# Dispatch maximum subtracted on TensorE on every even step, scores issued in one group, and another opening

## The diff under test

On every even step from 16 on (56 of the 128), VectorE writes the negated maximum as float32r, TensorE adds it to the logits in their PSUM bank by a matmul of the identity with a broadcast of it, and ScalarE takes the exponential out of PSUM; VectorE's subtraction of these steps goes, and the bank is released by the exponential. The eight score matmuls of a window, before in two groups of four on steps 1 and 2, are one group on step 1 in another order. In the opening TensorE runs 36 matmuls on a mask ahead of the first transposes and 5 behind them, ScalarE and VectorE make the first inverse root (a square root, a reciprocal), and ScalarE loads the table of the exponential after the first splits. The statistics of the later token tiles come a step or two earlier, and VectorE takes up GpSimd's inverse roots two steps behind the variances, where it was one. The first three quarters' slots are transposed one or two steps earlier.

```diff
--- before.py
+++ after.py
@@ -52,7 +52,7 @@
 HIGHEST = 3e38
 CLIP_LOW, CLIP_HIGH = -33000.0, 65000.0
 
-LN_BATCHES = {8: range(OWN, 4 * OWN), 18: range(4 * OWN, NTT)}
+LN_BATCHES = {6: range(OWN, 4 * OWN), 17: range(4 * OWN, NTT)}
 X_STEP = {g: N0 - 5 + OWN * (g - 1) for g in range(1, NXG)}
 C_WINDOW = [4 + 2 * t for t in range(OWN)]
 
@@ -83,11 +83,11 @@
 
 
 def via_pool(n):
-
-
-
-
     return n % 2 == 1 and n < E_STEP and (n - 1) % (2 * WIN) != 2 * WIN - 2
+
+
+def via_pe(n):
+    return n % 2 == 0 and n >= N0
 
 
 def copies(n):
@@ -98,13 +98,18 @@
     return sum(via_pool(k) for k in range(n))
 
 
+def pe_steps(n):
+    return sum(via_pe(k) for k in range(n))
+
+
 def dve_steps(n):
-    return n - pool_steps(n)
+    return n - pool_steps(n) - pe_steps(n)
 
 
 LAST_STEP = STEPS + LAG
 FULL_AT = [N0 + (j + 1) * (NTT - OWN) - 1 for j in range(NQ)]
 SLOTS_A = NQ - 1
+SLOT_STEP = [N0 + (j + 1) * (NTT - OWN) + k for j, k in enumerate((5, 6, 5))]
 FIRST_SLOTS, LAST_SLOTS = range(QT * SLOTS_A), range(QT * SLOTS_A, NST)
 E_STEP = FULL_AT[SLOTS_A - 1] + LAG + 3
 TANH_STEPS = [(E_STEP + 2 * c + 1, E_STEP + 2 * c + 2) for c in range(SLOTS_A)]
@@ -113,7 +118,7 @@
 MIX_BESIDE = {E_STEP + 10: 4, STEPS - 2: 1, STEPS - 1: 1, STEPS: 1}
 PHI_STEP = {1: 1, 2: 3, 3: 6}
 PHI_SUB_STEP = {1: 0, 2: 2, 3: 5}
-STATS_STEP = {**{n: range(OWN * (n - 3), OWN * (n - 2)) for n in (4, 5, 6)},
+STATS_STEP = {**{n: range(OWN * (n - 2), OWN * (n - 1)) for n in (3, 4, 5)},
               **{n: range(4 * OWN + 2 * (n - 9), 4 * OWN + 2 * (n - 8)) for n in range(9, 17)}}
 
 
...
@@ -173,6 +179,7 @@
 
         disp = sb("disp", [P, R, BK])
         gmax, dsum, dinv = (sb(n, [P, R, EB]) for n in ("gmax", "dsum", "dinv"))
+        gneg = sb("gneg", [P, 4, EB], F32R)
         slots = sb("slots", [P, NS_])
         xres = slots[:, 0:PT]
         comb = sb("comb", [P, OWN, NS_])
...
@@ -374,10 +382,10 @@
                     if at in C_NORM:
                         combine_piece(t, C_NORM.index(at), csum, c_inv, ALU.mult, c_norm)
 
-            nc.gpsimd.memset(ident[:], 0.0).then_inc(s_const, 1)
+            nc.gpsimd.memset(ident, 0.0).then_inc(s_const, 1)
             nc.gpsimd.memset(mask[:], 0.0).then_inc(s_const, 1)
             pool.wait_ge(s_const, 2)
-            nc.gpsimd.affine_select(out=ident[:], in_=ident[:], compare_op=ALU.not_equal, fill=1.0, base=0,
+            nc.gpsimd.affine_select(out=ident_r[:], in_=ident, compare_op=ALU.not_equal, fill=1.0, base=0,
                                     pattern=[[-1, P]], channel_multiplier=1).then_inc(s_const, 1)
 
             nc.gpsimd.affine_select(out=mask[:, P:S], in_=mask[:, P:S], compare_op=ALU.is_ge, fill=MASKED, base=0,
@@ -391,7 +399,7 @@
             pool.wait_ge(ones_set, 2)
             nc.gpsimd.memset(power[:], -0.5).then_inc(power_set, 1)
             pool.wait_ge(power_set, 1)
-            inverse_roots(range(OWN), ln, 1, ln_pow)
+            pool.wait_ge(ln, NLN)
             subtract_last_row(0)
             split_projections(0)
             for n in range(LAST_STEP):
...
@@ -442,11 +450,20 @@
 
                     if copied(n - 2):
                         pe.wait_ge(lg_copy, copies(n - 1))
+                    elif via_pe(n - 2):
+                        pe.wait_ge(d_exp, n - 1)
                     else:
                         pe.wait_ge(d_sub, dve_steps(n - 1))
                 cols = slice(t * P, (t + 1) * P)
                 product3(pe, bank(n), xT[0][:, cols], xT[1][:, cols], phiT[0][:, quarter(j)], phiT[1][:, quarter(j)]
                          ).then_inc(lg_mm, 1)
+
+            def shift(n):
+                if n < STEPS and via_pe(n):
+                    pe.wait_ge(g_done, n + 1)
+                    pe.matmul(by_expert(bank(n)), ident_r[:],
+                              gneg[:, n // 2 % 4, :].unsqueeze(2).to_broadcast([P, EB, NP_]), start=False, stop=True,
+                              skip_group_check=True).then_inc(shifted, 1)
 
             def dispatch(n):
                 if not 0 <= n < STEPS:
@@ -460,9 +477,9 @@
                 pe.matmul(ps_x[:, 0, :], xn[:, t, :], disp[:, n % R, :], start=opens(n), stop=closes(n)
                           ).then_inc(xt_mm, 1)
 
-            def scores(v, part):
+            def scores(v):
                 u, b = v // 2, v % 2
-                if b == 0 and part == 0:
+                if b == 0:
                     pe.wait_ge(qk_out, G * (u + 1))
 
                 def head(i, tile):
@@ -476,21 +493,19 @@
                     return pe.matmul(to, queries, keys, start=(i, tile) in ((0, 1), (1, 0), (1, 1)), stop=True,
                                      skip_group_check=True)
 
-                if part == 0:
-                    take_bank(1, (max_done, 2 * G * v + 2))
-                    head(0, 1)
-                    take_bank(0, (max_done, 2 * G * v + 8))
-                    head(1, 0)
-                    head(2, 1).then_inc(s_mm[1], 1)
-                    head(3, 0).then_inc(odd_half, 1)
-                else:
-                    take_bank(2, (max_done, 2 * G * v + 4))
-                    head(1, 1)
-
-                    pe.wait_ge(odd_half, v + 1)
-                    head(0, 0)
-                    head(3, 1).then_inc(s_mm[2], 1)
-                    head(2, 0).then_inc(s_mm[0], 1)
+                take_bank(1, (max_done, 2 * G * v + 2))
+                head(0, 1)
+                take_bank(0, (max_done, 2 * G * v + 8))
+                head(1, 0)
+                head(3, 0).then_inc(odd_half, 1)
+                head(2, 1).then_inc(s_mm[1], 1)
+                take_bank(2, (max_done, 2 * G * v + 4))
+                head(1, 1)
+                head(3, 1).then_inc(s_mm[2], 1)
+
+                pe.wait_ge(odd_half, v + 1)
+                head(0, 0)
+                head(2, 0).then_inc(s_mm[0], 1)
 
             def transpose_probabilities(v, order):
                 pe.wait_ge(norm0_done, v + 1)
...
@@ -595,8 +610,8 @@
                 u = w_ // 2
                 if i == 0 and 1 <= w_ <= NV:
                     transpose_probabilities(w_ - 1, T_ORDER[(w_ - 1) % 2])
-                if i in (1, 2) and w_ < NV:
-                    scores(w_, i - 1)
+                if i == 1 and w_ < NV:
+                    scores(w_)
                 if i == 3 and 1 <= w_ < NV:
                     output(w_ - 1)
                 if w_ % 2 == 0:
@@ -615,8 +630,15 @@
                         j = C_OUT.index(at)
                         transpose_combine(t, j, C_BANK[j])
 
+            def warm_up(count):
+                for _ in range(count):
+                    pe.matmul(ps_out[:, 0, :].rearrange("p (a b) -> p a b", a=2), mask[:, 0:P],
+                              mask[:].unsqueeze(1).to_broadcast([P, 2, S]), start=True, stop=True)
+
             pe.wait_ge(s_const, 4)
+            warm_up(36)
             transpose_tokens(0, 0)
+            warm_up(5)
             for i, k in enumerate((1, 2)):
                 project(0, i, k)
             logits(0)
@@ -633,7 +655,7 @@
                     if n == X_STEP[g]:
                         transpose_tokens(g, x_bank(g))
                 for j in range(SLOTS_A):
-                    if n == FULL_AT[j] + LAG + 3:
+                    if n == SLOT_STEP[j]:
                         transpose_slots(j, 2)
                     if n == HIDDEN_STEP[j]:
                         transpose_hidden(j, 2)
@@ -643,6 +665,7 @@
                 dispatch(n - LAG)
                 if n + 1 < STEPS:
                     logits(n + 1)
+                shift(n)
                 if n == 0:
                     project(0, 3, 1)
 
@@ -702,12 +725,19 @@
 
             def dispatch_exp(n):
                 if 0 <= n < STEPS:
-                    if via_pool(n):
+                    part = disp[:, n % R, :]
+                    if via_pe(n):
+                        act.wait_ge(shifted, pe_steps(n + 1))
+
+                        wait(act, xt_mm, n - R + 1)
+                        src = bank(n)
+                    elif via_pool(n):
                         act.wait_ge(p_sub, pool_steps(n + 1))
+                        src = part
                     else:
                         act.wait_ge(d_sub, dve_steps(n + 1))
-                    part = disp[:, n % R, :]
-                    nc.scalar.activation(part, part, ACT.Exp).then_inc(d_exp, 1)
+                        src = part
+                    nc.scalar.activation(part, src, ACT.Exp).then_inc(d_exp, 1)
 
             def keep_slots(n):
 
@@ -824,15 +854,20 @@
             act.dma_start(phi_raw[:, quarter(0)], phi_tb[:, quarter(0)]).then_inc(phi_in[0], 16)
             act.dma_start(phi_last[:, quarter(0)], phi_end[quarter(0)].partition_broadcast(P)).then_inc(phi_in[0], 16)
             act.wait_ge(warm, 1)
-            nc.scalar.activation(spare[:], spare[:], ACT.Exp)
+            nc.scalar.activation(spare[:], spare[:], ACT.Sqrt)
+            act.wait_ge(ln, 1)
+            nc.scalar.activation(root[:], var[:, 0:OWN], ACT.Sqrt).then_inc(ln_root, 1)
```

(40 more changed lines are left out.)

## What the kernel has to compute

```python
def reference(x, Wq, Wk, Wv, Wo, lq1, lk1, lq2, lk2, phi_w, phi_b, expert_w, expert_b):   # x: 16 x 256 x 128
    xn = _layernorm(x, axis=-1)
    return x + attn(xn, ...) + ffn(xn, phi_w, phi_b, expert_w, expert_b)

def attn(x, ...):            # 16 heads of 64, two causal softmaxes of each head, 256 tokens a sequence
    lam = exp(lq1 . lk1) - exp(lq2 . lk2) + 0.8
    o = softmax(mask(q1 k1' / 8)) @ v1 - lam * softmax(mask(q2 k2' / 8)) @ v2
    return (0.2 * o) @ Wo

def ffn(x, phi_w, phi_b, expert_w, expert_b):      # 64 experts of 32 slots: 2048 columns
    logits = (x @ phi_w.T + phi_b).reshape(t, z, 64, 32)
    D = softmax(logits, axis=3)          # dispatch: over the 32 slots of one expert
    C = softmax(logits, axis=2)          # combine: over the 64 experts
    X = einsum('tznp,tzd->npd', D, x)    # summed over all 4096 tokens
    X = tanh(normalise(clip(X, -33000.0, 65000.0)))
    Y = einsum('npd,ndH->npH', X, expert_w) + expert_b[:, None, :]
    return einsum('tznp,npH->tzH', C, Y)
```

## The kernel as it stood

| | before |
|---|---|
| time, median of 2 runs | 421.43 us (419.9 and 422.95) |
| the profiled execution: its time, the span of its slowest core | 419.59 us, 417.7 us |
| span of the eight cores | 413.6 to 417.7 us |
| busy: PE, DVE, POOL, ACT | 372.5, 341.6, 284.6, 286.5 us (89, 82, 68, 69%) |
| PE matmuls of 512 float32r columns in the opening (19.12 to 20.40 us) | one each 0.43 us |
| granted clock 20 to 40 us, 40 to 62 us, 100 to 300 us | 0.83, 0.85, 1.00 |
| POOL inverse root of the first batch, at 9.97 us | 1.03 us |
| chain that ended last, by engine | PE 35%, DVE 26%, ACT 16%, issue 11%, POOL 8% |

### Its profile

The page is one execution under the profiler, slowest core; times in us unless marked ns, Lnnn a source line. Parts: engine busy times, 40 slices in busy tenths (PEclk is TensorE's granted clock), DMA queues, the critical chain, the costliest instruction groups (busy, mean ns, idle before and its releaser), DMA issues.

```text
span 417.7 us, 6494 instructions; the slowest of 8 cores (413.6 to 417.7 us)
## 1 busy us (share of the span) xinstructions
PE 372.5 (89%) x1848; PEld 235.4 (56%) x1848; DVE 341.6 (82%) x880; ACT 286.5 (69%) x750; POOL 284.6 (68%) x266
## 2 busy tenths in 40 slices
PE   0578858989998999699999999999999899999986
PEld 0445435555665756466666656666657466566533
DVE  1479886987989899989998999989878788769831
ACT  1478558869797978559768977696959469535620
POOL 2439764658677987979699969898888554334420
PEclk9996969999999999999999999999999899999999
DMA  7880500000100010000100010002000000400000
GB/s 173 272 161 1 235 11 0 3 0 2 44 1 2 0 46 0 1 2 1 46 1 2 0 45 2 0 2 69 2 2 2 0 1 2 163 39 2 1 0 27
DMA packets 6062, 14.20 MB, mean 34 GB/s; under 512 B 510, under 2 KB 2814, under 8 KB 5388
## 3 DMA queue, kind: packets, MB, share of 16 engines
q1 hardware_dynamic: 5740, 13.27, 10.5%
q10 hardware_dynamic: 288, 0.52, 0.6%
HBM read 13.50 MB, written 0.26 MB: 33 GB/s over the span
## 4 chain that ended last, share of the span: by engine, by line
PE 35%; DVE 26%; ACT 16%; issue 11%; POOL 8%; DMA 2%; POOLq 0%; DVEq 0%; ACTq 0%
PE ps_x L460 11%; DVE disp L923 4%; POOL disp L346 4%; DVE gmax L916 4%; DVE dsum L930 4%; DVE e L976 3%; PE ps_a L476 3%; ACT e L744 3%; PE ps_l L140 3%; PE ps_l L142 3%; PE ps_l L141 3%; PE ps_o L521 3%; ACT disp L710 3%; DVE cstat_by_quarter L1009 2%; PE ps_out L589 2%
## 5 line engine op out<-in xcount | busy, mean ns | idle before, releaser
L346 POOL TENSOR_TENSOR disp<-disp,dinv 128x512 f32<-128x512 f32 x128 | 133.1, 1061 | 42.6 <-DVE dinv L940 42.6
L460 PE MATMUL ps_x<-disp,xn 128*128 128x512 f32 x256 | 137.3, 620 | 9.9 <-POOL disp L346 7.3
L140 PE MATMUL ps_l<-phiT,xT 128*128 128x512 f32 x128 | 100.0, 781 | 0.1
L930 DVE TENSOR_REDUCE dsum<-disp 128x16 f32<-128x512 f32 x128 | 86.8, 679 | 10.3 <-ACT disp L710 10.2
L710 ACT ACTIVATE disp<-disp 128x512 f32<-128x512 f32 x128 | 80.7, 631 | 17.7 <-POOL disp L327 15.0
L744 ACT ACTIVATE e<-e,neg_max 128x256 f32<-128x256 f32 (+1 forms) x128 | 56.8, 448 | 21.4 <-DVE neg_max L976 21.1
L327 POOL TENSOR_TENSOR disp<-disp,gmax 128x512 f32<-128x512 f32 x40 | 42.0, 1051 | 37.5 <-DVE gmax L916 37.1
L916 DVE TENSOR_REDUCE gmax<-ps_l 128x16 f32<-128x512 f32 x72 | 48.6, 676 | 14.2 <-PE ps_l L142 13.6
L460 PEld LDWEIGHTS ps_x<-disp,xn 128*128 128x128 f32 x256 | 41.3, 191 | 28.7 <-issue 13.5
L141 PE MATMUL ps_l<-phiT,xT 128*128 128x512 f32 x128 | 51.4, 401 | 0.0
L142 PE MATMUL ps_l<-phiT,xT 128*128 128x512 f32 x128 | 51.4, 401 | 0.0
(11 more groups left out here) (112 smaller groups left out, 643.7 us busy)
## 6 DMA issues: line engine op xcount, KB each, us to landing
w_raw<-w SPq DMA_DIRECT2D x7, 448.0 KB, 3.3
phi_raw<-expert_w SPq DMA_DIRECT2D x2, 1024.0 KB, 5.5
phi_last<-expert_w SPq DMA_DIRECT2D x2, 1024.0 KB, 7.4
xn<-x SPq DMA_DIRECT2D x1, 1024.0 KB, 15.2
eb<-expert_b SPq DMA_DIRECT2D x4, 256.0 KB, 10.5
phi_raw<-phi_tb SPq DMA_DIRECT2D x3, 256.0 KB, 6.9
phi_last<-phi_end SPq DMA_DIRECT2D x3, 256.0 KB, 7.7
xn<-x SPq DMA_DIRECT2D x1, 768.0 KB, 12.6
```

What stands on the lines that cost most here:

```text
L140: pe.matmul(out, w_hi, m_hi, start=start, stop=False, skip_group_check=True)
L346: nc.gpsimd.tensor_tensor(part, part, dinv[:, n % R, :].unsqueeze(2).to_broadcast([P, EB, NP_]), ALU.mult).then_inc(d_norm, 1)
L460: pe.matmul(ps_x[:, 0, :], xn[:, t, :], disp[:, n % R, :], start=opens(n), stop=closes(n)).then_inc(xt_mm, 1)
L930: nc.vector.tensor_reduce(dsum[:, n % R, :], by_expert(disp[:, n % R, :]), AX.X, ALU.add).then_inc(d_sum, 1)
```

## Timing with the edit

The edit saved 0.72% of the run time.

| | before | after |
|---|---|---|
| median of all executions | 421.11 us (29) | 429.96 us (30) |
| undisturbed executions | 418.1 to 423.1 us | 416.35 to 419.14 us (12) |
| ratio after / before | | 0.9928, 95% interval 0.9906 to 0.9949 |
| span of core 2 in the trace, granted clock | 417.7 us, 0.979 | 412.0 us, 0.988 |
| median span of the undisturbed cores in the trace | 415.7 us (8) | 413.8 us (4) |

What follows compares the result with a forecast made beforehand. TensorE and VectorE were taken to bound the kernel together, each also waiting for the other. Sum: 421.4 - 8 (subtraction) + 2 (new wait) - 5 (roots) - 1 (opening) = about 409.5 us, range 400 to 421.

Steps and rivals of the forecast that it cites:

- the largest term: Even steps: 38 us of VectorE subtractions replaced by 13 us of TensorE passes, claimed to bring 8 us.
- PE has little idle time to give, and I count a third, 8 us.: Loop: up to 38 - 13 = 25 us could come back if VectorE's lateness holds TensorE back; a third counted, 8 us.
- The forecast's own way to slower: TensorE alone bounds: 13 us of passes in full, bank hold 17 us more, ending at 445 us; over 2% slower 0.07.
- The wait of the logits for the exponential: Logits n+2 need step n's maximum, pass and exponential; TensorE stalls some 0.3 us on steps without attention, about 2 us.
- The joined scores: Score matmuls of a window joined in one group: 0 to 1 us gained.
- The inverse roots and the opening: Roots taken up a step later, 5 us; opening with faster matmuls and shorter root, less a table load, 1 us.
- The halved clock: In the wake of VectorE's wait for GpSimd's inverse roots; most of the wait goes with later take-up, 5 us.

## Looking back

### Why the prediction was wrong

**The measured outcome and its main cause.** The kernel became 3.0 us faster (ratio 0.9928) where 12 us were forecast. That about 418 us still lies between the 400 and 421 us of the forecast is luck: the largest term had the wrong sign. The main cause is that the subtraction on TensorE, which was to bring 6 us net, costs 3.0 us: with it undone and the rest of the change kept, the kernel took 415.3 us, ratio 0.9856. All other parts together (joined scores, opening, inverse roots, earlier slots) brought 6.1 us, and the subtraction took half of it back.

**The step that failed: "PE has little idle time to give, and I count a third, 8 us."** The forecast set 38 us of relieved VectorE work against 13 us of passes and took a third of the difference, without a row that gave the third. But only VectorE time for which TensorE stood idle can come back, and a pass is paid on TensorE in every even step. In steps 16 to 104 TensorE was packed, its instructions following each other without a gap, for 223 to 228 of 243.4 us; 15 to 18 us of idle time, by two ways of counting, was all there was to give. Put in alone, without the other parts of the change, the subtraction added 9.2 us of packed time and removed 3.6 us of idle there, and the whole kernel went from 421.5 to 429.8 us. The busy time of PE, 48.77 of 50 us, had pointed to it: the forecast named it and then reckoned from VectorE's side. The forecast's own way to slower had the mechanism, TensorE as the bound, but its 30 us of cost are far above the 8.4 us that were measured.

**The wait of the logits for the exponential, forecast at 2 us.** The wait exists: on core 2 of the changed kernel the logits matmul stood 4.8 us for ScalarE's exponential, and with the pass left out 7.5 us on the slowest core. Its price in the kernel's time stays open. With the exponential moved ahead of ScalarE's copy that wait fell to 2.9 us and the kernel was no faster (419.8 us), because other waits grew. What is shown is the sum: with the pass left out and the hold kept, the kernel took 412.6 us, 2.3 us less than with the subtraction on VectorE. So the 38 us of relief, less the price of the hold, were worth 2.3 us, where the forecast had 19 us (a third of 25 us, less 2 us, with the 13 us of passes put back). The pass itself costs the other 5.3 us. Part of the relieved time VectorE spent in a wait that the forecast did not have: on core 2 it stood 11.5 us for ScalarE's copies, 1.8 us before.

**The joined scores, forecast at 0 to 1 us, were under-sized.** Alone they brought 1.8 us (419.6 us). With the passes in the loop they bring 5.1 us: with the scores back in two groups the changed kernel took 422.8 us. A group of eight takes 1.51 us to the next start where two groups of four took 1.06 us each, 0.6 us in each of 16 windows, which I had not read from the spacings. The parts depend on each other: with the passes TensorE has less idle time, and more of the saved matmul time counts. The subtraction cost 8.4 us alone and 3.0 us in company; 3.3 us of that difference are the joined scores (5.1 against 1.8 us), the other 2.0 us the opening, the roots and the slots.

**The inverse roots and the opening, forecast at 6 us, had about the right size with wrong parts.** They were not run alone. By difference they bring, with the slots transposed earlier, 4.3 us (415.3 us against 419.6 us with the joined scores alone) or, with the passes in both, 6.3 us (ratio 1.0049 against 1.0199). The opening was worth more than the forecast 1 us at first: the sum of step 0 came 2.4 us earlier, and the first projections had their matmuls of 512 columns 0.23 us apart instead of 0.43 us, which is 2.4 instead of 1.2 GHz by the columns (the granted clock of the first 20 us reads 1.00 in both traces), after 36 matmuls on the mask had kept TensorE busy from 2 us on. By step 4 only 0.5 us of it was left. The roots brought less than the forecast 5 us: at step 16 the kernel was 3.0 us ahead in all. The halved clock that the forecast saw in the wake of the wait mostly stayed: from 20 to 62 us the granted clock was 0.84 on all eight cores before, and 0.88 on three of the four undisturbed cores after, 0.84 on the fourth. The wait for GpSimd's root went, but the four small instructions of VectorE behind it became slow. VectorE's timeline of core 2 after:

```profile
39.91 1.29 DVE L924 SCALAR_TENSOR_TENSOR half<-first 128x12 f32<-128x12 f32 x1
41.23 0.97 DVE L927 TENSOR_TENSOR half<-half,var 128x12 f32<-128x12 f32 x1
42.24 0.97 DVE L929 SCALAR_TENSOR_TENSOR rstd<-half,first 128x12 f32<-128x12 f32 x1
43.25 0.97 DVE L932 SCALAR_TENSOR_TENSOR shift<-mv,rstd 128x12 f32<-128x12 f32 x1
```

and GpSimd's in the same stretch:

```profile
39.27 1.90 POOL L360 TENSOR_TENSOR e<-e,inv 128x1024 f32<-128x1024 f32 x1
41.12 1.06 POOL L335 TENSOR_TENSOR disp<-comb,gmax 128x512 f32<-128x512 f32 x1
42.13 2.06 POOL L354 TENSOR_TENSOR disp<-disp,dinv 128x512 f32<-128x512 f32 x2
44.14 1.29 POOL L317 TENSOR_TENSOR a_w<-w_raw,a_w 128x512 fp32r<-128x512 f32 x1
```

Each VectorE instruction on 12 columns ends within 0.06 us of the end of one of GpSimd's, at 41.2, 42.2, 43.2 and 44.2 us (the line "x2" is two of 1.03 us). Together they took 4.2 us. Before, the first of the four ran beside a GpSimd instruction (46.50 to 47.76 us) and took 1.22 us, and the other three, with GpSimd idle, took 0.17 us each, on core 5:

```profile
46.57 1.22 DVE L888 SCALAR_TENSOR_TENSOR half<-first 128x12 f32<-128x12 f32 x1 [1.06 <-POOL first L339]
47.82 0.17 DVE L891 TENSOR_TENSOR half<-half,var 128x12 f32<-128x12 f32 x1
48.03 0.17 DVE L893 SCALAR_TENSOR_TENSOR rstd<-half,first 128x12 f32<-128x12 f32 x1
48.23 0.17 DVE L896 SCALAR_TENSOR_TENSOR shift<-mv,rstd 128x12 f32<-128x12 f32 x1
```

There GpSimd had nothing to do from 47.8 to 49.8 us. So 2.4 us of what the later take-up saved went into these three instructions. The Trainium skill's GPSIMD Engine Reference, Specifications, says that GpSimd shares its SBUF interfaces with VectorE and contends with VectorE instructions of two SBUF inputs. By that rule the four would be slowed, since all four have two, and the trace agrees. No run isolated it.

**A term left out: the slots transposed earlier.** In the kernel before, the first three quarters' transposes took a bank just handed to the scores, and stood for VectorE's maximum of them. Its wait on core 2 (us in total, times, longest):

```profile
PE ps_a L563 <- DVE neg_max L976: 3.6, 2, 1.9
```

After, no transpose of slots waits for the attention maximum. From step 48 to 56, the first quarter's place, the changed kernel with the subtraction back on VectorE gained 3.9 us on the kernel before, and the kernel before with the joined scores alone 0.5 us. Part was lost again later; no run has it by itself.

**What was right.** VectorE's relief was real (a subtraction of 0.68 us less on each of 56 steps; busy 167.70 us after against 186.39 us before from 100 to 300 us), the pass costs 0.21 us of TensorE against the forecast 0.23, and ScalarE's exponential did not grow (597 ns out of PSUM, 636 out of SBUF).

### What to carry to other kernels

Moving work from a second engine to the fullest one is priced on the fullest one: measure how far its instructions are packed, by the spacing of their starts, and take its idle time as the most that any relief of another engine can return. A loop of engines that each run in program order gave back only part of any relief here. Of the 6.7 us of matmul time that the joined scores save in steps 16 to 104 (11 windows of 0.61 us), 0.9 us came back in the kernel before and 4.3 us with the passes in the loop. A gap between two groups of matmuls can be made up within the next group, so idle time is counted over both together. When a wait is taken off VectorE, look at what GpSimd does at the new time of small two-input instructions.

### What the runs showed of the hardware that was not expected

- Four VectorE instructions on 12 columns, two SBUF inputs each, took 1.29 and 0.97 us beside GpSimd's tensor instructions and ended with GpSimd's; three of them took 0.17 us each with GpSimd idle.
- Three logits matmuls of 512 float32r columns behind a float32 dispatch product of two took 1.55 us together with it, whether they started 0.45 or 0.77 us behind its start.
